# Weighted sums as four column tiles of 32, softmax denominators inverted in five operations, and GpSimd's splits, bias and memset at other places

## The chip, the cores and the metric

The kernel runs on one core of a Trainium2 chip. A core has a matrix engine (TensorE, "PE" in the rows; its weight loads are "PEld"), a vector engine (DVE), a scalar engine (ACT), GpSimd (POOL), a queue that issues transfers (SP), the on-chip memory SBUF and eight accumulation banks called PSUM. The engines run on their own and meet at semaphores. The metric is the device time of one execution in microseconds (us), lower is better.

## The reference

Four decoder layers run one after another on x of shape (2, 512, 128), each with self-attention, cross-attention to a context of 32 tokens, and a feed-forward part, each behind a layer norm. Layer 0 has 16 heads of width 8 and a causal mask and is done by code of its own. Layers 1 to 3 are alike, without a mask, and the change concerns their self-attention:

```python
q = (x @ wq).reshape(b, n, 16, 64); k = ...; v = ...
sim = einsum('bihd,bjhd->bhij', q, k) * 64 ** -0.5
attn = softmax(sim, axis=-1)
out = einsum('bhij,bjhd->bihd', attn, v).reshape(b, n, 1024)
x = out @ wo + bo + x
...
```

Behind it come cross-attention (`x = cross_attention(...) + bo2 + x`) and a gated feed-forward part (`h * gelu(gate)`), each with a bias row that is added to all tokens.

## The kernel before

Work on layers 1 to 3 goes batch by batch: six groups `g` (three layers by two batches). A group's self-attention is eight **couples** `c`, each of two heads of width 64 that lie on partitions 0 to 63 and 64 to 127. While the couples of group g run, the rest of group g-1 (output projection, cross-attention, feed-forward, the layer norm for the next layer) is slipped in between: the **tail**. Every engine has its own instruction list, written out by hand; a tail is a Python generator that yields places, and `fill.upto(n)` emits the pieces whose place is reached. Couple i of a group covers places 4i to 4i+3, so place 20 is the start of couple 5. The order on an engine is the order of the code; an instruction whose semaphore is not there holds up all behind it on that engine.

One couple, for four blocks `s` of 128 keys with 512 queries each:

- TensorE makes q, k and v (`project` and `values`), the row maxima (`row_max`, DVE reduces them, `turn_max` turns them) and the scores of block s, transposed, keys on partitions (`scores`).
- ACT takes the exponential of a block, 128x1024 for both heads, into `room` (`exps`).
- TensorE multiplies it with V into one PSUM bank, head 0 on partitions 0 to 63 and head 1 on 64 to 127 (`weighted`, L1974). Blocks 0 and 1 follow each other directly; block 2, then `denominators`, then block 3 follow each other one couple later.
- GpSimd adds the four blocks of exponentials (`key_sum`, L578 for the first two, L582 for the rest) into Psum, and TensorE sums that over the keys with a matrix of ones, in four column tiles of 32, for head e and half `half` of the queries (`denominators`, L1995). The first addition of a couple waits until the denominators before have been read, and the denominators wait for the last addition (`p_sum`).
- DVE turns the sums (`inverse_sums`), inverts them in eight operations of 32x8 into Lc (L1312), and spreads them (L1316); GpSimd multiplies (`normalise`, L596) into the rows that the output projection reads.

Some operands are split into a rounded high part and a remainder. ACT writes the high part of the next layer's q and k weights (`weights_hi`, L892) and GpSimd the remainder (`weights_lo`, L495), one pair of heads after each couple of a layer's second batch. GpSimd also writes the remainder of the layer norm's output (`hT_lo`, L490; the k projections of that batch's next layer wait for it), the numbers for a norm (`rstd_of`, L446 to L451), the bias rows (`bias_of`, L456), the scaling of the cross-attention's weights (L541, which TensorE waits for before it turns them, L1694) and, once per layer, a memset of 128x2048 (`zero_blocks`, L571) that ACT's `fold_context` waits for.

Of the kernel before, what the change touches and what calls it, by code (L numbers as in the profile page):

```python
# [6 lines left out]
B, T, C = 2, 512, 128  # L7
# [60 lines left out]
def decoder_stack_kernel(nc, x_in, ctx_t, tgt_mask, enc_mask, consts, w0_qk, w0, wk0, vec0, rows0,  # L68
# [13 lines left out]
    with ctx:  # L82
# [188 lines left out]

        def nth(h, n=1, i=0):
            return (h + B) * n + i + 1
# [11 lines left out]
        FIRST = -B  # L285
        FIRST_GATE_BANK = (F0, F1, M0, M0 + 1)
# [137 lines left out]
        def _(pool):  # L424
# [80 lines left out]
            def first_tail():  # L505
# [19 lines left out]
                yield 22  # L525
                pool.wait_ge(vec_loaded, 64)
                bias_of(ln_nth(h, ATTN), b, rl[:, 0, 0, :])

            def tail(h):
# [16 lines left out]
                bias_of(ln_nth(h, FF), b, ff_bias_row(h))  # L546
                if l + 1 < LOOP_LAYERS:
                    yield 20
                    rstd_of(ln_nth(h, ATTN), b)
                    yield 21  # L550
                    hT_lo(h + B)
                    yield 22
                    pool.wait_ge(vec_loaded, 32 * max(2, l + 2))
                    bias_of(ln_nth(h, ATTN), b, rl[:, (l + 1) % 2, 0, :])
# [13 lines left out]
            def zero_blocks(l):  # L568
                yield 22
# [56 lines left out]
            ahead = Filler(tail(-1), zero_blocks(0))  # L626
            for g in range(HALVES):
                l, b = layer_of(g), batch_of(g)
                fill = ahead if g == 0 else Filler(tail(g - 1), *([zero_blocks(l)] if b == 0 else []))
                for i in range(PAIRS):  # L630
# [15 lines left out]
                    if b == 1 and l + 1 < LOOP_LAYERS:  # L646
                        weights_lo(l + 1, i)
# [5 lines left out]
        def _(act):  # L653
# [308 lines left out]
            for g in range(HALVES):  # L962
                l, b = layer_of(g), batch_of(g)
                fill = ahead if g == 0 else Filler(tail(g - 1), *([fold_context(l)] if b == 0 else []))
                for i in range(PAIRS):
# [19 lines left out]
                    if b == 1 and l + 1 < LOOP_LAYERS:  # L985
                        weights_hi(l + 1, i)
# [6 lines left out]
        def _(dve):  # L993
# [95 lines left out]
            def first_tail():  # L1089
# [46 lines left out]
                dve.wait_ge(bias_added, ln_nth(h, CROSS))  # L1136
# [4 lines left out]
                dve.wait_ge(bias_added, ln_nth(h, FF))  # L1141
# [3 lines left out]
            def tail(h):  # L1145
# [8 lines left out]
                dve.wait_ge(bias_added, b + 1 if l < 0 else ln_nth(h - B, ATTN))  # L1154
# [36 lines left out]
                dve.wait_ge(bias_added, ln_nth(h, CROSS))  # L1191
# [19 lines left out]
                dve.wait_ge(bias_added, ln_nth(h, FF))  # L1211
# [18 lines left out]
            def last_tail():  # L1230
# [7 lines left out]
                dve.wait_ge(bias_added, ln_nth(h - B, ATTN))  # L1238
# [30 lines left out]
                dve.wait_ge(bias_added, ln_nth(h, CROSS))  # L1269
# [9 lines left out]
                dve.wait_ge(bias_added, ln_nth(h, FF))  # L1279
# [24 lines left out]
            def inverse_sums(c):  # L1304
# [3 lines left out]
                for own in range(4):  # L1308
                    e, half = own // 2, own % 2
                    first = Lt[32 * own:32 * own + 32, 0:T // 2].rearrange("p (n r) -> p n r", r=32)[:, :, 0]  # L1310
                    for j in (2 * e, 2 * e + 1):
# [920 lines left out]
```

## Time and profile before

| | |
|---|---|
| median of 3 runs | 1076.82 us (1074.39 to 1078.59) |
| the profiled execution | 1075.69 us, its span 1073.9 us |
| TensorE | 1003.3 us busy, 93% |
| DVE, ACT, GpSimd | 62%, 54%, 57% busy |
| mean granted clock of TensorE | 0.989 |

The profile is of one execution. The span runs from the first instruction to the last; the time has 1.8 us around it. The busy time of TensorE is a modelled one: matmuls overlap, so a matmul that waits in the array for one before it counts as busy. What a matmul costs is read from the starts of successive groups instead.

### The profile page before, as it was taken

Reading aid. Unit: us, or ns where it says so; the run is one execution under the profiler, and the core shown is the slowest. Engines: PE = TensorE matmul, PEld = TensorE weight load, DVE = VectorE, ACT = ScalarE, POOL = GpSimd, SP = SyncE. Lnnn points to the kernel's source line nnn. Section 1 sums busy time; section 2 is a strip of 40 time slices with the busy share of each in tenths; the row PEclk is TensorE's granted clock in tenths of the full one; section 3 lists DMA queues with packets and bytes.
Section 4 is the critical chain, followed back from the end, with each engine's and each line's share of the span. In section 5 each row is a group of like instructions: output and inputs, shape, how many; then the busy total and the mean of one; then the engine's idle time right before and its main releaser. Section 6 shows DMA issues by size and latency. Waiting matters only on the chain.

```text
span 1073.9 us, 16126 instructions
## 1 busy us (share of the span) xinstructions
PE 1003.3 (93%) x6020; PEld 575.1 (54%) x6020; DVE 670.2 (62%) x1450; ACT 583.0 (54%) x878; POOL 612.2 (57%) x522
## 2 busy tenths in 40 slices
PE   8899998799999999899999999998999999999978
PEld 5554655445555554455546565454654566455546
DVE  4865651567565676666765658666586656856452
ACT  3465645346665457554575545765457564665322
POOL 6324322266665767676666657658675576664621
PEclk9999999899999999999999999999999999999999
DMA  3240201000022000002001200000000000000000
GB/s 89 69 114 21 59 1 40 1 2 1 1 70 69 1 2 1 1 6 75 1 1 38 70 1 1 2 1 1 1 2 1 30 1 1 1 1 11 1 1 11
DMA packets 14078, 21.33 MB, mean 20 GB/s; under 512 B 1841, under 2 KB 11665, under 8 KB 13329
## 3 DMA queue, kind: packets, MB, share of 16 engines
q1 hardware_dynamic: 12848, 19.77, 6.1%
q8 instruction: 49, 0.80, 0.3%
q10 hardware_dynamic: 1056, 0.52, 0.2%
q14 instruction: 29, 0.23, 0.1%
q0 software_dynamic: 96, 0.00, 0.0%
HBM read 17.67 MB, written 0.52 MB: 17 GB/s over the span
## 4 chain that ended last, share of the span: by engine, by line
PE 56%; DVE 22%; POOL 8%; ACT 8%; issue 5%; DMA 1%; SPq 0%; POOLq 0%; ACTq 0%; DVEq 0%
PE ps L1974 10%; PE ps L1957 8%; DVE mcol L1295 5%; PE ps L1624 3%; DVE Lc L1312 3%; PE ps L1933 3%; POOL Psum L582 2%; PE ps L1761 2%; PE ps L1724 2%; ACT xhat L664 2%; PE ps L1886 2%; PE ps L1492 2%; PE ps L1919 2%; DVE stats L999 2%; PE ps L1728 2%
## 5 line engine op out<-in xcount | busy, mean ns | idle before, releaser
L1295 DVE TENSOR_REDUCE mcol<-ps 128x2 f32<-128x1024 f32 x192 | 233.0, 1214 | 140.7 <-PE ps L1933 139.5
L918 ACT ACTIVATE room<-ps 128x1024 f32<-128x1024 f32 x192 | 196.6, 1024 | 183.8 <-PE ps L1962 98.1
L582 POOL TENSOR_TENSOR Psum<-Psum,room 128x1024 f32<-128x1024 f32 x94 | 222.8, 2371 | 27.6 <-ACT room L918 24.7
L1974 PE MATMUL ps<-room,V 128*64 128x512 f32 x768 | 197.2, 614 | 0.0
L578 POOL TENSOR_TENSOR Psum<-room 128x1024 f32<-128x1024 f32 x48 | 113.4, 2363 | 118.5 <-PE ps L1995 101.8
L1957 PE MATMUL ps<-QK,KD 64*128 64x512 f32 x576 | 100.7, 427 | 5.4 <-ACT room L918 5.1
L1957 PE MATMUL ps<-QK 64*128 64x512 f32 x576 | 103.9, 411 | 0.0
L1974 PEld LDWEIGHTS ps<-room,V 128*64 128x64 f32 x768 | 42.5, 135 | 80.2 <-issue 75.0
L1933 PE MATMUL ps<-QK 64*128 64x512 f32 x384 | 84.1, 432 | 1.3 <-DVE QM L1299 0.9
L1312 DVE RECIPROCAL Lc<-O_l 32x8 f32<-32x8 f32 x384 | 74.8, 195 | 12.1
L596 POOL TENSOR_TENSOR room<-O_l,spread 128x512 f32<-128x512 f32 x47 | 60.2, 1280 | 22.9 <-issue 18.6
L1957 PEld LDWEIGHTS ps<-QK 64*128 64x128 f32 x576 | 51.1, 186 | 37.9 <-issue 28.8
L703 ACT ACTIVATE room<-ps 128x1024 f32<-128x1024 f32 (+2 forms) x48 | 42.4, 883 | 51.1 <-PE ps L1480 51.0
L1957 PEld LDWEIGHTS ps<-QK,KD 64*128 64x128 f32 x576 | 46.9, 186 | 37.2 <-ACT room L918 23.4
L1919 PEld LDWEIGHTS ps<-room,hT 128*128 128x128 f32 x384 | 49.0, 197 | 29.3 <-issue 28.7
L924 ACT ACTIVATE O_l<-ps 128x512 f32<-128x512 f32 x48 | 28.6, 596 | 64.3 <-PE ps L1974 64.3
L664 ACT ACTIVATE xhat<-x,shift,rstd 128x128 f32<-128x128 f32 x96 | 39.5, 483 | 41.0 <-POOL shift L451 41.0
L1919 PE MATMUL ps<-room,hT 128*128 128x128 f32 x384 | 54.7, 287 | 6.2 <-DVE O_l L1306 4.6
L446 POOL TENSOR_TENSOR veps<-mv,eps 128x4 f32<-128x4 f32 x24 | 4.8, 201 | 95.4 <-DVE mv L1004 95.4
L1886 PE MATMUL ps<-hTh,Wh 128*128 128x512 f32 x96 | 48.0, 500 | 7.0 <-ACT V L911 3.4
L470 POOL TENSOR_TENSOR pool_pad<-mhalf 128x1 f32<-128x1 f32 x32 | 6.2, 193 | 82.5 <-ACT room L703 82.5
L588 POOL TENSOR_TENSOR QK<-K_step,KD 128x384 fp32r<-128x384 f32 x48 | 48.4, 1009 | 3.9 <-ACT KD L903 3.9
(243 smaller groups left out, 1886.8 us busy)
## 6 DMA issues: line engine op xcount, KB each, us to landing
wraw<-in_w_attn SPq DMA_DIRECT2D x3, 1024.0 KB, 6.1
wx<-in_w_cross SPq DMA_DIRECT2D x3, 1024.0 KB, 7.8
room<-in_w_attn SPq DMA_DIRECT2D x3, 1024.0 KB, 5.8
wc<-in_w_ctx SPq DMA_DIRECT2D x3, 768.0 KB, 6.0
wf<-in_w_ff SPq DMA_DIRECT2D x3, 768.0 KB, 7.3
QK<-hTl SPq DMA_DIRECT2D x32, 64.0 KB, 2.0
wqk<-in_w_qk SPq DMA_DIRECT2D x8, 129.0 KB, 2.3
wf<-in_w SPq DMA_DIRECT2D x1, 768.0 KB, 7.3
```

Source lines behind the costliest of these rows:

```text
L578: pool.tensor_tensor(Psum[:, :, :], Pt[:, c % 2, 0, :, :], Pt[:, c % 2, 1, :, :], ALU.add)\
L582: ins = pool.tensor_tensor(Psum[:, :, :], Psum[:, :, :], Pt[:, c % 2, s, :, :], ALU.add)
L596: pool.tensor_tensor(On[:, c % PAIRS, :], Osb, spread[:, :], ALU.mult).then_inc(o_norm, 1)
L664: ins = act.activation(xhat[:, n % TB, :], x[:, n, :], ACT.Identity, bias=shift[:, n:n + 1], scale=rstd[:, n:n + 1])
L918: act.activation(Pt[:, c % 2, s, :, :], ps[:, S0:S0 + 2, :], ACT.Exp, scale=SCALE).then_inc(s_exp, 1)
L1295: dve.tensor_reduce(mcol[:, :, t], ps[:, M0:M0 + 2, :], X, ALU.max, negate=True).then_inc(d_max, 1)
L1312: dve.reciprocal(Lc[32 * j:32 * j + 32, half * 8:half * 8 + 8], first).then_inc(l_rec, 1)
L1886: pe.matmul(ps[:, X_BANK, :], Wh[:, i, own], hTh[:, cols], start=True, stop=False)
L1919: mm = pe.matmul(ps[:, X_BANK, t * C:(t + 1) * C], hT[:, tokens_of(b, t)], of_v(l, i), start=True, stop=True)
L1933: mm = pe.matmul(ps[:, M0 + e, :], q[own, QHI, t * 128:(t + 1) * 128], q[own, KHI, :], start=True, stop=True)
L1957: mm = pe.matmul(ps[:, S0 + e, :], k_part[own, :], q[own, q_part, :], start=n + s == 0, stop=n == 2 and s > 0, skip_group_check=True)
L1974: mm = pe.matmul(ps[own, O_BANK, :], V[:, c % 2, s, own], Pt[:, c % 2, s, e, :], start=s == 0, stop=s == TB - 1)
```

## The change

There are four edits. **(1)** `weighted` issues four matmuls of 32 output partitions for each block instead of two of 64; tiles j = 0 and 1 stream the same exponentials of head 0, tiles 2 and 3 those of head 1. **(2)** `inverse_sums` inverts all 128 rows into both column halves at once, waits for that, and then writes the four quarters that belong to the other row block: five operations instead of eight. **(3)** The pairs of weights are split after couples 1, 3, 4 and 5 (three, two, one and two of them, `NEXT_WEIGHTS`) instead of one after each couple, on ACT and GpSimd alike. **(4)** On GpSimd the bias row of self-attention is added a group later at place 17 instead of place 22, `hT_lo` moves from place 21 to 22, that is from ahead of couple 5's additions to behind the first of them, and the memset from place 22 to the start of place 20, ahead of the norm. `bias_nth` counts the additions in their new order for DVE's waits.

```diff
+        def bias_nth(h, part):
+            if h == FIRST and part != ATTN:
+                return B + part
+            return 3 * h + (13, 8, 9)[part]
...
+        NEXT_WEIGHTS = ((), (0, 1, 2), (), (3, 4), (5,), (6, 7), (), ())
...
                 hT_lo(0)
-                yield 22
-                pool.wait_ge(vec_loaded, 64)
-                bias_of(ln_nth(h, ATTN), b, rl[:, 0, 0, :])
...
                 yield 14.5
                 bias_of(ln_nth(h, FF), b, ff_bias_row(h))
+                yield 17
+                pool.wait_ge(vec_loaded, 32 * max(2, layer_of(h - 1) + 2))
+                bias_of(ln_nth(h - 1, ATTN), batch_of(h - 1), rl[:, (layer_of(h - 1) + 1) % 2, 0, :])
                 if l + 1 < LOOP_LAYERS:
                     yield 20
                     rstd_of(ln_nth(h, ATTN), b)
-                    yield 21
+                    yield 22
                     hT_lo(h + B)
-                    yield 22
-                    pool.wait_ge(vec_loaded, 32 * max(2, l + 2))
-                    bias_of(ln_nth(h, ATTN), b, rl[:, (l + 1) % 2, 0, :])
...
             def zero_blocks(l):
-                yield 22
+                yield 20
                 pool.wait_ge(fo_ready, nth(2 * l - 1))
                 pool.memset(late[:, 0:4 * T], 0.0).then_inc(zeroed_b, 1)
...
-                fill = ahead if g == 0 else Filler(tail(g - 1), *([zero_blocks(l)] if b == 0 else []))
+                fill = ahead if g == 0 else Filler(*([zero_blocks(l)] if b == 0 else []), tail(g - 1))
...
                     if b == 1 and l + 1 < LOOP_LAYERS:
-                        weights_lo(l + 1, i)
+                        for pair in NEXT_WEIGHTS[i]:
+                            weights_lo(l + 1, pair)
...
-                        weights_hi(l + 1, i)
+                        for pair in NEXT_WEIGHTS[i]:
+                            weights_hi(l + 1, pair)
...
-                dve.wait_ge(bias_added, ln_nth(h, CROSS))
+                dve.wait_ge(bias_added, bias_nth(h, CROSS))
...
-                for own in range(4):
-                    e, half = own // 2, own % 2
-                    first = Lt[32 * own:32 * own + 32, 0:T // 2].rearrange("p (n r) -> p n r", r=32)[:, :, 0]
-                    for j in (2 * e, 2 * e + 1):
-                        dve.reciprocal(Lc[32 * j:32 * j + 32, half * 8:half * 8 + 8], first).then_inc(l_rec, 1)
-                dve.wait_ge(l_rec, 8 * (c + 1))
+                first = Lt[:, 0:T // 2].rearrange("p (n r) -> p n r", r=32)[:, :, 0]
+                dve.reciprocal(Lc.rearrange("p (h n) -> p h n", h=2), first.unsqueeze(1).to_broadcast([128, 2, T // 64]))\
+                   .then_inc(l_rec, 1)
+                dve.wait_ge(l_rec, 5 * c + 1)
+                for j in range(4):
+                    other = j + 1 if j % 2 == 0 else j - 1
+                    half = other % 2
+                    dve.reciprocal(Lc[32 * j:32 * j + 32, half * 8:half * 8 + 8], first[32 * other:32 * other + 32, :])\
+                       .then_inc(l_rec, 1)
+                dve.wait_ge(l_rec, 5 * (c + 1))
...
                 pe.wait_ge(s_exp, 4 * c + s + 1)
-                for e in range(2):
-                    own = slice(D * e, D * e + D)
-                    mm = pe.matmul(ps[own, O_BANK, :], V[:, c % 2, s, own], Pt[:, c % 2, s, e, :],
+                for j in range(4):
+                    own = slice(32 * j, 32 * j + 32)
+                    mm = pe.matmul(ps[own, O_BANK, :], V[:, c % 2, s, own], Pt[:, c % 2, s, j // 2, :],
                                    start=s == 0, stop=s == TB - 1)
```

On TensorE, at the second half of a couple, block 2 of the weighted sums, the denominators and block 3 stand in a row (then the values of the next couple). Before:

```order
L1933 MATMUL ps<-QK 128x512 x2
L1974 MATMUL ps<-room,V 64x512 x2
L1995 MATMUL ps<-Psum,ones_c 32x256 x4
L1974 MATMUL ps<-room,V 64x512 x2
L1919 MATMUL ps<-room,hT 128x128 x4
```

And in the changed program, whose line numbers are a little higher:

```order
L1942 MATMUL ps<-QK 128x512 x2
L1983 MATMUL ps<-room,V 32x512 x4
L2004 MATMUL ps<-Psum,ones_c 32x256 x4
L1983 MATMUL ps<-room,V 32x512 x4
L1928 MATMUL ps<-room,hT 128x128 x4
```

Nothing moved; the three groups in the middle now all have tiles of 32 output partitions. (A float32 matmul of this list is two entries in the trace.)

On GpSimd, from the end of couple 4 to the end of couple 5 in the second batch of a layer (Wl is the remainder of weights, veps to shift the norm, hTl the remainder of the norm's output, Psum the additions, room the normalised rows, x the bias). Before:

```order
L495 TENSOR_TENSOR Wl<-wraw,Wh 128x256
L446 TENSOR_TENSOR veps<-mv,eps 128x4
L447 TENSOR_TENSOR less<-mv,minus 128x4
L449 TENSOR_TENSOR rstd<-veps,mhalf 128x4
L451 TENSOR_TENSOR shift<-less,rstd 128x4
L490 TENSOR_TENSOR hTl<-hT,hTh 128x512
L578 TENSOR_TENSOR Psum<-room 128x1024
L596 TENSOR_TENSOR room<-O_l,spread 128x512
L588 TENSOR_TENSOR QK<-K_step,KD 128x384
L456 TENSOR_TENSOR x<-x,rl 128x512
L582 TENSOR_TENSOR Psum<-Psum,room 128x1024 x2
```

After:

```order
L501 TENSOR_TENSOR Wl<-wraw,Wh 128x256
L452 TENSOR_TENSOR veps<-mv,eps 128x4
L453 TENSOR_TENSOR less<-mv,minus 128x4
L455 TENSOR_TENSOR rstd<-veps,mhalf 128x4
L457 TENSOR_TENSOR shift<-less,rstd 128x4
L581 TENSOR_TENSOR Psum<-room 128x1024
L599 TENSOR_TENSOR room<-O_l,spread 128x512
L591 TENSOR_TENSOR QK<-K_step,KD 128x384
L496 TENSOR_TENSOR hTl<-hT,hTh 128x512
L585 TENSOR_TENSOR Psum<-Psum,room 128x1024 x2
L501 TENSOR_TENSOR Wl<-wraw,Wh 128x256 x2
```

The remainder hTl went behind three operations, and the bias is gone from here. In a layer's first batch the memset, which stood behind the bias, is gone from here as well and stands ahead of veps.

On GpSimd, from couple 1 to the start of couple 2 in the second batch of a layer (late is the cross-attention's weights). Before:

```order
L588 TENSOR_TENSOR QK<-K_step,KD 128x384
L582 TENSOR_TENSOR Psum<-Psum,room 128x1024 x2
L495 TENSOR_TENSOR Wl<-wraw,Wh 128x256
L541 TENSOR_TENSOR late<-late,crec 128x512 x4
```

After:

```order
L591 TENSOR_TENSOR QK<-K_step,KD 128x384
L585 TENSOR_TENSOR Psum<-Psum,room 128x1024 x2
L501 TENSOR_TENSOR Wl<-wraw,Wh 128x256 x3
L544 TENSOR_TENSOR late<-late,crec 128x512 x4
```

Two more splits stand ahead of the scaling of the cross-attention's weights.

## Rows read from the trace of the kernel before

**Rows 1.** Window of the couples: us; busy PE, PEld, DVE, ACT, POOL; clock

```profile
204.00:1025.00 821.00, 788.52 (x4783) 437.01 (x4784) 539.83 (x1134) 468.99 (x703) 533.77 (x369) 0.99 0.04 13
```

**Rows 2.** Lines of TensorE: busy us, mean ns, idle us before, what ended it

```profile
L1919 PE MATMUL ps<-room,hT 128*128 128x128 f32 x384 | 54.7, 287 | 6.2 <-DVE O_l L1306 4.6 <-DVE QK L1290 0.8 <-DVE K_step L1286 0.7
L1886 PE MATMUL ps<-hTh,Wh 128*128 128x512 f32 x96 | 48.0, 500 | 7.0 <-ACT V L911 3.4 <-DVE K_step L1286 2.7 <-POOL hTl L490 0.8
...
L1939 PE MATMUL ps<-cst,mcol 128*68 128x128 f32 x48 | 13.8, 288 | 6.8 <-DVE mcol L1295 4.9
```

**Rows 3.** Waits: engine and line, for what: us in total, times, longest us

```profile
PE ps L1995 <- POOL Psum L582: 8.2, 5, 2.7
```

**Rows 4.** Timeline of TensorE: start us, us from first start to last end

```profile
418.51 1.08 PE L1974 MATMUL ps<-room,V 128*64 128x512 f32 x4
419.52 0.64 PE L1995 MATMUL ps<-Psum,ones_c 128*32 128x256 f32 x8
420.09 1.08 PE L1974 MATMUL ps<-room,V 128*64 128x512 f32 x4
421.10 1.99 PE L1724 MATMUL ps<-hT,wf 128*128 128x512 f32 x4
...
428.88 1.94 PE L1974 MATMUL ps<-room,V 128*64 128x512 f32 x8
```

**Rows 5.** Timeline of TensorE in layer 0: tiles of 32, 512 then 384 columns

```profile
97.38 1.71 PE L1492 MATMUL ps<-room 128*32 128x512 f32 x16
```

**Rows 6.** Timeline of GpSimd, couple 5 of a second batch

```profile
443.34 1.28 POOL L490 TENSOR_TENSOR hTl<-hT,hTh 128x512 fp32r<-128x512 f32 x1 [4.89 <-ACT hT L673]
444.57 2.38 POOL L578 TENSOR_TENSOR Psum<-room 128x1024 f32<-128x1024 f32 x1
...
449.10 1.30 POOL L456 TENSOR_TENSOR x<-x,rl 128x512 f32<-128x512 f32 x1
450.36 4.88 POOL L582 TENSOR_TENSOR Psum<-Psum,room 128x1024 f32<-128x1024 f32 x2
```

**Rows 7.** Timelines of ACT and TensorE around that couple

```profile
440.03 1.00 ACT L918 ACTIVATE room<-ps 128x1024 f32<-128x1024 f32 x1
...
451.54 1.08 PE L1974 MATMUL ps<-room,V 128*64 128x512 f32 x4
```

**Rows 8.** Window behind the wait that ends this couple, columns as in rows 1

```profile
456.00:459.40 3.40, 3.40 (x12) 1.79 (x11) 2.72 (x10) 0.60 (x1) 2.60 (x2) 0.51 0.00 0
```

**Rows 9.** Timeline of couple 5 of a first batch

```profile
570.20 0.69 DVE L1149 TENSOR_TENSOR x<-ps,x 128x512 f32<-128x512 f32 x1 [3.76 <-PE ps L1761]
572.29 0.20 POOL L446 TENSOR_TENSOR veps<-mv,eps 128x4 f32<-128x4 f32 x1 [4.50 <-DVE mv L1004]
585.93 1.81 POOL L571 MEMSET late<- 128x2048 f32 x1
```

**Rows 10.** Timeline of DVE: inversion and spread; an inversion of 128x16

```profile
368.40 1.77 DVE L1312 RECIPROCAL Lc<-O_l 32x8 f32<-32x8 f32 x8
370.21 0.71 DVE L1316 STREAM_TRANSPOSE spread<-Lc 128x512 f32<-128x512 f32 x1
...
383.46 0.25 DVE L1174 RECIPROCAL crec<-csum 128x16 f32<-128x16 f32 x1
```

**Rows 11.** Timeline from couple 1 to couple 2 of a second batch

```profile
379.01 0.73 POOL L495 TENSOR_TENSOR Wl<-wraw,Wh 128x256 fp32r<-128x256 f32 x1
379.70 1.04 POOL L541 TENSOR_TENSOR late<-late,crec 128x512 f32<-128x512 f32 x1
381.19 0.63 PE L1694 MATMUL ps<-cst,late 128*128 128x128 f32 x4 [0.25 <-DVE late L1163]
```

**Rows 12.** Timeline: the split behind couple 0; GpSimd's wait in couple 4

```profile
363.70 0.40 ACT L892 ACTIVATE Wh<-wraw 128x256 fp32r<-128x256 f32 x1
365.06 0.74 PE L1957 MATMUL ps<-QK,KD 64*128 64x512 f32 x4 [0.56 <-ACT room L918]
...
420.34 2.35 POOL L578 TENSOR_TENSOR Psum<-room 128x1024 f32<-128x1024 f32 x1 [4.70 <-PE ps L1995]
```

More of the change, by code:

```diff
@@ L625, in _ @@
             key_steps_lo(0)
-            ahead = Filler(tail(-1), zero_blocks(0))
+            ahead = Filler(zero_blocks(0), tail(-1))
             for g in range(HALVES):
                 l, b = layer_of(g), batch_of(g)
-                fill = ahead if g == 0 else Filler(tail(g - 1), *([zero_blocks(l)] if b == 0 else []))
+                fill = ahead if g == 0 else Filler(*([zero_blocks(l)] if b == 0 else []), tail(g - 1))
                 for i in range(PAIRS):
@@ L1140, in first_tail @@
                 dve.wait_ge(fo_ready, nth(h))
-                dve.wait_ge(bias_added, ln_nth(h, FF))
+                dve.wait_ge(bias_added, bias_nth(h, FF))
                 add_rows().then_inc(ff_added, 1)
@@ L1153, in tail @@
                 dve.wait_ge(op_ready, nth(h))
-                dve.wait_ge(bias_added, b + 1 if l < 0 else ln_nth(h - B, ATTN))
+                dve.wait_ge(bias_added, b + 1 if l < 0 else bias_nth(h - B, ATTN))
                 add_rows().then_inc(o_done, 1)
@@ L1190, in tail @@
                 dve.wait_ge(co_ready, nth(h, TB, TB - 1))
-                dve.wait_ge(bias_added, ln_nth(h, CROSS))
+                dve.wait_ge(bias_added, bias_nth(h, CROSS))
                 add_rows().then_inc(c_added, 1)
@@ L1210, in tail @@
                 dve.wait_ge(fo_ready, nth(h))
-                dve.wait_ge(bias_added, ln_nth(h, FF))
+                dve.wait_ge(bias_added, bias_nth(h, FF))
                 add_rows().then_inc(ff_added, 1)
@@ L1237, in last_tail @@
                 dve.wait_ge(op_ready, nth(h))
-                dve.wait_ge(bias_added, ln_nth(h - B, ATTN))
+                dve.wait_ge(bias_added, bias_nth(h - B, ATTN))
                 add_rows().then_inc(o_done, 1)
@@ L1268, in last_tail @@
                 dve.wait_ge(co_ready, nth(h, TB, TB - 1))
-                dve.wait_ge(bias_added, ln_nth(h, CROSS))
+                dve.wait_ge(bias_added, bias_nth(h, CROSS))
                 add_rows().then_inc(c_added, 1)
@@ L1278, in last_tail @@
                 dve.wait_ge(fo_ready, nth(h))
-                dve.wait_ge(bias_added, ln_nth(h, FF))
+                dve.wait_ge(bias_added, bias_nth(h, FF))
                 add_rows().then_inc(ff_added, 1)
```

## The prediction

> **What bounds the kernel now.** I cut the span into layer 0, the 48 couples and the last tail, since the change touches only the second. The couples take 821.0 us, and in them TensorE is busy for 788.5, DVE for 540, GpSimd for 534, ACT for 469 [rows 1]. So TensorE sets the pace, and the other engines matter only where TensorE waits for them. The idle time ahead of TensorE's lines tells where that is: 6.8 us ahead of the turn of the maxima, 4.9 of them put on DVE's reduction; 6.2 ahead of the values, mostly for DVE's transpose of the sums; 7.0 ahead of the projections, half of it for ACT's copy of V [rows 2]. The list of waits adds 8.2 us in only five places, where the denominators wait for GpSimd's last addition [rows 3]. These are the places that edits 2, 3 and 4 can reach. Edit 1 works on TensorE's own time, and that is read from starts in the timeline, since the busy time counts a matmul that stands in the array behind another.
>
> **Edit 1, four column tiles.** Eight entries of `weighted` (two blocks) end 1.94 us after the first starts, four end after 1.08 [rows 4]. So a block streams for 0.86 us, and the 0.22 left over is the way in and out. From the start of block 2 to the start of the denominators is 1.01 us, from there to block 3 is 0.57, from there to the next work 1.01 [rows 4]. The denominators stream half as many columns, 0.43. Each of the three thus costs about 0.15 beyond its streaming (1.01 - 0.86, 0.57 - 0.43, 1.01 - 0.86), although all three lie side by side: the middle one has tiles of 32 columns, the outer ones of 64. I take that price to belong to the change of tile width, because two blocks of one width follow each other at 0.86 without it [rows 4].
>
> Do four tiles of 32 stream as fast as two of 64? Layer 0 has such a burst: a block of 512 and one of 384 columns, sixteen entries, in 1.71 us [rows 5]. At the rate of two tiles it would be 0.86 + 0.75 x 0.86 + 0.22 = 1.73. So they do, and their way in and out costs no more. With the change, block 2, denominators and block 3 are one burst, and two of the three prices go: 2 x 0.145 = 0.29 us in each couple, 48 x 0.29 = 13.9 us. Blocks 0 and 1 stay one burst and gain nothing. Not all of it stays: where TensorE next waits for DVE's transpose or ACT's V anyway [rows 2], it arrives 0.15 earlier and waits 0.15 longer. I estimate two such couples in each of the six groups, 12 x 0.15 = 1.8 us. I take **12.1 us**. Bounds: 0, if the price is not the width's; 13.9, if nothing is absorbed.
>
> The page on TensorEngine Tiling (Array Packing) of the Trainium skill speaks against this edit: its section on performance considerations gives every matmul an overhead of some 60 cycles and advises against splitting what is small already. The change adds 384 matmuls, 768 entries of the trace; at 2.4 GHz an estimate by that figure is 19.2 us, more than the edit's gain. The sixteen entries of [rows 5] do not show it.
>
> **Edit 4, GpSimd's order.** In couple 5 of a second batch GpSimd stood idle for 4.89 us for the layer norm's output before it could write hTl, and the additions queued behind that [rows 6]. Their input had been there: ACT's exponential of block 1 ended at 440.03 + 1.00 = 441.03 [rows 7]. In the new order the first addition, the normalising and the remainder of the keys (444.57 to 449.10, 4.53 us) start at 441.03 and end at 445.6, when hT is long there (443.34). Then hTl takes 444.57 - 443.34 = 1.23, to 446.8, and the two additions 4.88, to 451.7 [rows 6]. The bias, 1.26, is gone from here. TensorE starts block 2 at 451.54 [rows 7] and is ready for the denominators 0.9 later, at 452.4. So the wait, 2.7 at its longest [rows 3], goes, with 0.7 us to spare. In a first batch the memset, 1.81, leaves as well; the spare time is larger there. At its new place the memset starts when TensorE has finished the feed-forward rows (570.20, when DVE adds them) and ends at 572.0, before GpSimd gets the statistics at 572.29, for which it idled 4.50 us [rows 9]. The bias at place 17 lies in the 4.70 us that GpSimd waits in couple 4 [rows 12]; its next reader, DVE's addition, comes in the following group. I count all five waits as gone: 8.2 us [rows 3]. Behind the longest of them the granted clock was 0.51 for 3.4 us, the lower level of 1.2 GHz, after TensorE's idle [rows 8]; that cost another 3.4 / 2 = 1.7. Together **9.9 us**. Bounds: 0, if another operation makes the last addition late; 9.9.
>
> **Edit 2, inversions.** Eight operations took 1.77 us, 0.22 each [rows 10]. The new ones are one of 128x16, 0.25 by another of that size, a wait for it (the spread starts 0.04 after the last inversion, so 0.04), and four of 0.22: 1.17. DVE gains 0.60 us in each couple, 29 in all. On the path lies only what TensorE waits for the reduction that DVE does next, the 4.9 us of [rows 2], 0.1 on the mean of 48 turns and so within reach of 0.6. I take **5 us**. Bounds: 0, where the scores behind the turn would have waited for ACT anyway; 6.8, the whole idle time there.
>
> **Edit 3, splits.** Behind couple 0 of a second batch, ACT's rounding of weights (0.40) stands ahead of an exponential for which TensorE then waited 0.56 [rows 12]. It moves away, at most 2 x 0.40 gained; I take **0.6 us**, since operations on ACT overlap a little. Behind couple 1 there are now three splits. On GpSimd one of them runs from 379.01, the first scaling 0.69 later, for 1.04; TensorE turns the result at 381.19 [rows 11]. With 2 x 0.69 = 1.38 more the scaling ends at 382.1, and TensorE waits until then: 1.0 us, in two groups, **-2.0 us**. Bounds: 0 to -2.8. The splits behind couples 3 to 5 come where GpSimd waits (the 4.70 us of [rows 12]) or behind the additions.
>
> **The sum.** 12.1 + 9.9 + 5 + 0.6 - 2.0 = 25.6 us. The profiled execution took 1075.7; that gives 1050.1. It lay 1.1 below the median of the runs, so against that median I forecast **1051 us**, 2.4% faster.
>
> **Rivals.**
>
> - *The price is not the width's.* If each group of matmuls pays its 0.15 whatever stands ahead (for its semaphore, or its first weight load), edit 1 gives nothing: 1051 + 12 = 1063. For it: no row shows two different groups of one width side by side except the two blocks. Against it: those two have different weights and a semaphore as well, and pay nothing.
> - *GpSimd is late again.* The 0.7 us to spare in a second batch is thin. If the additions in couple 5 end later than TensorE in all five places, edit 4 gives nothing: 1061. Against it: in the first batches the memset and the bias are gone from ahead of the additions, 3.1 us more.
> - *Four tiles are slower than two, and the kernel is slower.* Here tiles 0 and 1 stream the same exponentials, as tiles 2 and 3 do; in layer 0 every tile has its own. If two tiles on one stream took turns, each of the 192 blocks would take 0.86 longer: +165, about 1203 with the rest of the sum. It decides from 25.6 / 192 = 0.13 us a block on. Against it: only that the rows show no such cost with four streams. A fixed cost for every added entry would be the same rival in small: at 0.13 us a block, that is 0.03 for each of four added entries, the gain is gone. [rows 5] bound it: sixteen entries came out within 0.02 us of the estimate.
>
> By the skill's 60 cycles the kernel would come to some 1070, since the 19.2 us eat most of the sum; by [rows 5] I give that one chance in fifty, inside the third rival.
>
> **Chances and range.** The forecast's mechanism 0.75; the first rival 0.10; the second 0.08; both together (1073) 0.02; the third 0.05. The forecast's own spread: if nothing is absorbed (+1.8), the turn's whole idle goes (+1.8), and the new wait of edit 3 is hidden (+2.0), it is 1045; and of the 32 us that TensorE was not busy in the couples [rows 1] the sum uses about 15, so that a part of the rest, some 5, may close up as well: 1040. To the other side the first two rivals reach 1063. **Range 1040 to 1064.** A measurement of this kernel can tell about 0.5%, 5.4 us, from no change. Faster by more than that 0.93, the same 0.03, slower 0.04.
>
> **What would show it.** Right: from block 2 to the work behind block 3, 2.30 us instead of 2.59, with 0.86 and 0.43 between the starts; no wait of the denominators for GpSimd, and no lower clock in the couples; the five inversions in 1.2 us, and little idle time ahead of the turn; a new wait of some 1 us ahead of the turn of the cross-attention's weights in two groups. Wrong: still 0.15 between block 2, denominators and block 3; steps of more than 0.86 in a block; a last addition that ends behind block 2; new idle time ahead of scores that wait for ACT, which would mean that ACT's chain of exponentials sets the pace once TensorE is quicker.

## The result and the profile after

The changed kernel took 1048.81 us, median of four runs (1047.41 to 1051.68), beside 1076.69 for the kernel before (four runs, 1074.39 to 1078.59). The ratio is 0.9738, 95% interval 0.972 to 0.9755: 2.6% faster. The profiled execution took 1047.41, its span 1045.7, that is 28.2 less than before. Line numbers are higher now: `weighted` L1983, `denominators` L2004, the values L1928, the projections L1895, the turn of the maxima L1948, the turn of the cross-attention's weights L1703.

Window of the couples, its ends moved as far as the first and the last couple moved; columns as in [rows 1]:

```profile
202.40:998.70 796.30, 769.77 (x5553) 441.13 (x5553) 518.00 (x995) 468.93 (x703) 535.99 (x370) 0.99 0.04 13
```

The couples are 24.7 us shorter than in [rows 1]. The other 3.5 of the 28.2 us lie where the edits change little or nothing: 1.6 in layer 0, whose work is the same, and 1.9 behind the couples. Layer 0 differs that much from execution to execution: in the fourteen traces of this document the first couple, measured as for the tables below, starts between 205.7 and 209.7 us. TensorE has 770 more entries in the couples, the new tiles, and yet 18.8 us less of busy time. DVE has 21.8 us less, GpSimd 2.2 more, ACT the same.

TensorE's lines, columns as in [rows 2]:

```profile
L1928 PE MATMUL ps<-room,hT 128*128 128x128 f32 x384 | 54.3, 286 | 8.2 <-DVE O_l L1311 7.3 <-DVE QK L1295 0.8
L1895 PE MATMUL ps<-hTh,Wh 128*128 128x512 f32 x96 | 47.9, 498 | 8.5 <-ACT V L915 4.9 <-DVE K_step L1291 2.7 <-POOL hTl L496 0.8
L2004 PE MATMUL ps<-Psum,ones_c 128*32 128x256 f32 x384 | 29.5, 379 | 0.0
L1703 PE MATMUL ps<-cst,late 128*128 128x128 f32 x96 | 14.6, 275 | 3.3 <-POOL late L544 2.5 <-DVE late L1168 0.8
L1948 PE MATMUL ps<-cst,mcol 128*68 128x128 f32 x48 | 13.1, 273 | 2.0 <-DVE mcol L1300 2.0
```

The denominators wait for nothing; before, they lost the 8.2 us of [rows 3]. The turn lost 6.8 us [rows 2] and now 2.0. The values and the projections wait longer than before, 8.2 and 8.5 us instead of 6.2 and 7.0: TensorE comes earlier, and what they wait for does not. At L1703 there is a new wait for GpSimd.

Timeline of TensorE in the stretch of [rows 4]:

```profile
414.61 1.06 PE L1983 MATMUL ps<-room,V 128*32 128x512 f32 x8
415.49 0.61 PE L2004 MATMUL ps<-Psum,ones_c 128*32 128x256 f32 x8
415.92 1.04 PE L1983 MATMUL ps<-room,V 128*32 128x512 f32 x8
416.89 1.98 PE L1733 MATMUL ps<-hT,wf 128*128 128x512 f32 x4
...
424.68 1.92 PE L1983 MATMUL ps<-room,V 128*32 128x512 f32 x16
```

From start to start it is 0.88, 0.43 and 0.97, together 2.28 us; before it was 1.01, 0.57 and 1.01, together 2.59. The two inner prices are gone. Two blocks of four tiles end after 1.92 us, two blocks of two tiles after 1.94 [rows 4].

Timelines of DVE, GpSimd and TensorE, the counterparts of [rows 10], [rows 11] and [rows 6], in this order:

```profile
365.04 0.25 DVE L1314 RECIPROCAL Lc<-O_l 128x16 f32<-128x16 f32 x1
365.33 0.87 DVE L1320 RECIPROCAL Lc<-O_l 32x8 f32<-32x8 f32 x4
...
375.50 2.12 POOL L501 TENSOR_TENSOR Wl<-wraw,Wh 128x256 fp32r<-128x256 f32 x3
377.59 1.04 POOL L544 TENSOR_TENSOR late<-late,crec 128x512 f32<-128x512 f32 x1
378.68 0.66 PE L1703 MATMUL ps<-cst,late 128*128 128x128 f32 x4 [1.25 <-POOL late L544]
...
436.90 2.38 POOL L581 TENSOR_TENSOR Psum<-room 128x1024 f32<-128x1024 f32 x1 [2.67 <-ACT room L922]
...
441.45 1.28 POOL L496 TENSOR_TENSOR hTl<-hT,hTh 128x512 fp32r<-128x512 f32 x1
442.69 4.92 POOL L585 TENSOR_TENSOR Psum<-Psum,room 128x1024 f32<-128x1024 f32 x2
...
448.20 0.61 PE L2004 MATMUL ps<-Psum,ones_c 128*32 128x256 f32 x8
```

The five inversions take 365.33 + 0.87 - 365.04 = 1.16 us instead of 1.77. Three splits now stand ahead of the scaling that TensorE waits 1.25 us for. In couple 5 GpSimd no longer waits ahead of hTl (4.89 us before), only 2.67 us for ACT's exponential ahead of the first addition; the last addition ends at 442.69 + 4.92 = 447.61, 0.59 ahead of the denominators at 448.20.

### The profile page after: what moved, and what is told of

Its sections match the earlier page's. It is cut to its first block, busy times and chain, and to the rows that moved or that the text cites. A ratio compares the mean times of both kernels' runs of the same rounds, so it can differ in the third digit from the quotient of the medians.

```text
span 1045.7 us, 17518 instructions
## 1 busy us (share of the span) xinstructions
PE 982.0 (94%) x6788; PEld 577.8 (55%) x6788; DVE 646.4 (62%) x1306; ACT 582.9 (56%) x878; POOL 613.2 (59%) x522
## 4 chain that ended last, share of the span: by engine, by line
PE 69%; DVE 11%; ACT 10%; POOL 5%; issue 3%; DMA 1%; SPq 0%; POOLq 0%; DVEq 0%; ACTq 0%
PE ps L1983 12%; PE ps L1966 11%; PE ps L1942 4%; PE ps L1928 4%; PE ps L1633 4%; ACT xhat L668 3%; PE ps L1895 3%; ACT room L922 2%; PE ps L1770 2%; POOL rstd L455 2%; PE ps L1733 2%; PE ps L1501 2%; DVE stats L1004 2%; PE ps L1489 2%; PE ps L1464 2%
## 5 line engine op out<-in xcount | busy, mean ns | idle before, releaser
L1983 PE MATMUL ps<-room,V 128*32 128x512 f32 x1536 | 193.3, 598 | 0.0
L1983 PEld LDWEIGHTS ps<-room,V 128*32 128x32 f32 x1536 | 40.2, 109 | 70.0 <-issue 61.5
L1928 PEld LDWEIGHTS ps<-room,hT 128*128 128x128 f32 x384 | 48.8, 196 | 31.3 <-issue 31.3
L1928 PE MATMUL ps<-room,hT 128*128 128x128 f32 x384 | 54.3, 286 | 8.2 <-DVE O_l L1311 7.3
L1895 PE MATMUL ps<-hTh,Wh 128*128 128x512 f32 x96 | 47.9, 498 | 8.5 <-ACT V L915 4.9
L915 ACT ACTIVATE V<-ps 128x512 f32<-128x512 f32 x48 | 28.5, 594 | 39.9 <-PE ps L1928 39.9
```

The lines of the kernel that those rows point to most:

```text
L1895: pe.matmul(ps[:, X_BANK, :], Wh[:, i, own], hTh[:, cols], start=True, stop=False)
L1928: mm = pe.matmul(ps[:, X_BANK, t * C:(t + 1) * C], hT[:, tokens_of(b, t)], of_v(l, i), start=True, stop=True)
L1983: mm = pe.matmul(ps[own, O_BANK, :], V[:, c % 2, s, own], Pt[:, c % 2, s, j // 2, :], start=s == 0, stop=s == TB - 1)
```

## The experiments

To see single edits I also took, from each trace, the start of the first matmul of every couple that subtracts the maxima (L1962 before, L1971 after), and from it the length of each couple. The tables below give length minus that of the same couple before, in us. The changed kernel, in its groups 1 (a second batch) and 4 (a first batch):

```
couple      0      1      2      3      4      5      6      7
group 1  -0.30  -0.62  -0.03  -0.36  -0.30  -0.03  -4.67  -0.63
group 4  -0.29  -0.33  -0.59  -0.36  -0.32  -0.02  -1.63  -0.63
```

### Edit 1 alone, and the width the other way round

The kernel before with the new `weighted`:

```diff
-                for e in range(2):
-                    own = slice(D * e, D * e + D)
-                    mm = pe.matmul(ps[own, O_BANK, :], V[:, c % 2, s, own], Pt[:, c % 2, s, e, :],
+                for j in range(4):
+                    own = slice(32 * j, 32 * j + 32)
+                    mm = pe.matmul(ps[own, O_BANK, :], V[:, c % 2, s, own], Pt[:, c % 2, s, j // 2, :],
```

> The kernel before with edit 1 alone (four column tiles of 32). By the theory the price of 0.15 us belongs to a change of tile width, so two of three prices go in each couple: from block 2 to the work behind block 3 2.30 us instead of 2.59, and 9 to 13 us off the time (about 1065), a little under the 13.9 of 48 couples since some couples wait for DVE or ACT behind it, and without edit 2 more of them do. If the price is not the width's: no change (1077). If two tiles on one stream take turns: some 165 us slower.

Measured: 1070.46 us (1069.27 to 1074.02), ratio 0.9933 (0.9912 to 0.9954) to 1077.55, so 7.1 us less, under the 9 to 13 that were expected.

Next, the weighted sums left in two tiles of 64, and the denominators put in two tiles of 64 as well. This sums one half of the queries only and leaves the other out, so it streams as long as before with half the matmuls:

```diff
-                    for j in range(4):
-                        e, half = j // 2, j % 2
-                        mm = pe.matmul(ps[32 * j:32 * j + 32, X_BANK, 0:T // 2], ones_c[:, 0:32],
-                                       part[:, e, half * (T // 2):(half + 1) * (T // 2)],
+                    for e in range(2):
+                        mm = pe.matmul(ps[64 * e:64 * e + 64, X_BANK, 0:T // 2], ones_c[:, 0:64],
+                                       part[:, e, 0:T // 2],
```

> The kernel before with two column tiles of 64, as it was, but the denominators in two tiles of 64 as well instead of four of 32, over as many columns: they sum the first half of the queries only and leave out the second, so the output is not the reference's. All three groups then have one width, 64. By the theory this gains as much as the four tiles do, 9 to 13 us, though no weighted sum is touched. If the gain came from four tiles being loaded or streamed faster than two, or the price belongs to each group whatever its width: no change (1077).

Measured: 1070.2 us (1067.87 to 1072.17), ratio 0.9931 (0.9915 to 0.9948): as much as the four tiles gain, and under the 9 to 13 as well. And the same edit in the changed kernel, where it makes the widths unlike again:

> The changed kernel (four tiles of 32) with the denominators in two tiles of 64, which sum the first half of the queries only and leave out the second. The widths are then 32, 64, 32. By the theory both prices come back: 2.59 us from block 2 to the work behind block 3, and 10 to 14 us more than the changed kernel, 1060 or a little more. If the gain was in the four tiles themselves: as the changed kernel, 1049.

Measured: 1057.87 us (1057.42 to 1061.47), 9.1 more than the changed kernel (8.6 by the two ratios, 0.9818 and 0.9738), where 10 to 14 were expected. Timelines of TensorE, first the kernel before with denominators of 64, then the changed kernel with them:

```profile
415.72 1.08 PE L1974 MATMUL ps<-room,V 128*64 128x512 f32 x4
416.62 0.60 PE L1994 MATMUL ps<-Psum,ones_c 128*64 128x256 f32 x4
417.06 1.03 PE L1974 MATMUL ps<-room,V 128*64 128x512 f32 x4
418.01 1.98 PE L1724 MATMUL ps<-hT,wf 128*128 128x512 f32 x4
```

```profile
418.05 1.06 PE L1983 MATMUL ps<-room,V 128*32 128x512 f32 x8
419.05 0.65 PE L2003 MATMUL ps<-Psum,ones_c 128*64 128x256 f32 x4
419.63 1.07 PE L1983 MATMUL ps<-room,V 128*32 128x512 f32 x8
420.62 1.98 PE L1733 MATMUL ps<-hT,wf 128*128 128x512 f32 x4
```

With one width the steps are 0.90, 0.44, 0.95 = 2.29; with two they are 1.00, 0.58, 0.99 = 2.57, whichever of the groups has which. So the price belongs to the change of width. The page TensorEngine Tiling (Array Packing) of the Trainium skill says in its section on tiling modes that changing the mode drains TensorE, while changing the tile does not; it gives no figure. The traces agree, and here a pair of changes costs 0.28 to 0.31 us. The cost for each matmul that the prediction weighed against this edit is not seen: the kernel with edit 1 has 768 entries more than the one before, the kernel with denominators of 64 has 196 fewer, and their times are 0.3 us apart. By the 60 cycles that the same page of the Trainium skill gives for each matmul, in its section on performance considerations, an estimate of that distance at 2.4 GHz would be 964 x 25 ns = 24 us.

In both kernels with one width in the place of two, the full gain of 0.3 shows in three couples of eight only (the table below has those of edit 1).

### Edit 2 alone, and edits 1 and 2 together

The kernel before with the five inversions, as the diff ahead of the prediction shows them:

> The kernel before with edit 2 alone (five inversions instead of eight). The inversions shrink from 1.77 to some 1.2 us and the idle time ahead of the turn of the maxima nearly goes (4.9 us on DVE's reduction). If that wait lies on the path, 4 to 5 us off, about 1072. The rival: in most couples the scores behind the turn wait for ACT's exponential or the shorter wait is part of a pair, and TensorE gains less than 3 us; edit 2 is then worth its 5 us only with edit 1, which alone turned 3 us into a longer wait ahead of that turn (4.9 to 7.9 us).

Measured: 1067.73 us (1066.98 to 1069.78), ratio 0.9912 (0.9898 to 0.9925) to 1077.56: 9.8 us less (8.1 to 11.0 by the interval), where 4 to 5 were expected and 6.8 was the upper bound in the prediction. Its trace shows where: couples 2, 3 and 7 are together 1.2 to 1.3 us shorter in each of groups 0 to 4, so about 7.4 in six groups as an estimate. The rest of the 9.8 is not pinned to a place; layer 0, which the edit doesn't touch, was 1.3 us shorter in this execution too. With both:

> The kernel before with edits 1 and 2. By the theory that edit 1's time went into longer waits for DVE's reduction, the two together give more than the sum of each alone: some 15 us off, about 1062, with 0.3 us less in nearly every couple and 0.6 in those that waited ahead of the turn. If edit 1 alone lost its time elsewhere: the sum of the two, 10 us or so.

Measured: 1059.43 us (1057.96 to 1062.29), ratio 0.9827 (0.9811 to 0.9843): 18.1 us less, where some 15 were expected. Couples of group 4 with edit 1, edit 2, and both:

```
couple      0      1      2      3      4      5      6      7
edit 1   -0.30  -0.24  +0.01   0.00  -0.32  -0.03  +0.04  -0.16
edit 2   -0.01   0.00  -0.60  -0.36   0.00  -0.01  +0.28  -0.29
both     -0.29  -0.33  -0.59  -0.35  -0.31  -0.03  -0.41  -0.59
```

Alone, edit 1 gains nothing in couples 2, 3 and 5 and half of it in 7; edit 2 gains where DVE was late for TensorE. Couple 5 stays: there the projection waits for ACT's V. Couple 6 holds the wait for GpSimd; there and at the turn of the maxima edit 1 loses what it gains in the couple. That edit 2 makes the couple longer is the clock's doing: with edit 2 alone TensorE ran at the lower level there, from ahead of block 2 until just ahead of the denominators, columns as in [rows 1]:

```profile
857.10:860.50 3.40, 3.40 (x14) 1.35 (x13) 1.23 (x1) 2.62 (x4) 3.02 (x2) 0.53 0.00 0
```

A fall of 3.4 us stands in couple 6 of its groups 1 to 3 as well, and with edit 1 alone in those of groups 0 to 3. With both edits it stands in groups 1 and 3 only, so part of what the two seem to be worth more together than apart is the clock's. Free of it is couple 7: 0.16 and 0.29 alone, 0.59 together.

Waits for the maxima, first in the kernel before, then with edit 2 alone; PEld is the weight load of the turn. Columns: engine and line, for what, us in total, times, longest.

```profile
PEld ps L1939 <- DVE mcol L1295: 20.5, 43, 1.8
PE ps L1939 <- DVE mcol L1295: 4.9, 8, 1.3
```

```profile
PEld ps L1943 <- DVE mcol L1295: 9.2, 37, 1.8
PE ps L1943 <- DVE mcol L1295: 2.0, 2, 1.3
```

The prediction used the 4.9 us. The time that edit 2 gained lies between that and the 20.5 - 9.2 = 11.3 us by which the weight load's waits fell. The matmul's idle time starts at the modelled end of the matmul before it, so part of a short wait counts as TensorE's busy time: ahead of the turns of couples 3 and 7 of group 4, which gain 0.36 and 0.29, the list for the kernel before has no wait of the matmul, but 0.57 and 0.55 of its weight load.

### Edit 4 alone, and all but edit 4

The kernel before with GpSimd's new order (bias at place 17, hTl behind the first addition, memset at place 20):

> The kernel before with edit 4 alone (GpSimd's remainder, bias and memset at their new places). By the theory the five waits of the denominators for GpSimd go, 8.2 us, and the spell at the lower clock behind one of them, up to 1.7: 8 to 11 us off, about 1067. If the additions are late all the same: no change, with the idle time still ahead of the denominators.

Measured: 1067.46 us (1067.25 to 1068.31), ratio 0.9901 (0.9886 to 0.9916): 10.1 us less. The denominators' line:

```profile
L1997 PE MATMUL ps<-Psum,ones_c 128*32 128x256 f32 x384 | 30.7, 391 | 0.0
```

No couple but 6 changes by more than 0.03 in groups 1 to 4: there it is -4.05 and -2.73 in second batches, -1.02 and -1.00 in first ones (and -1.00 in group 0). The -4.05 is the couple that held the spell at the lower clock [rows 8]; it lost 2.7 us to the wait, as did the couple with -2.73. The changed kernel without this edit:

> The changed kernel without edit 4: bias, hT_lo and memset where they were before the change. Theory: edit 4 is worth the same in company as alone (10.1 us), as it removes a wait of another engine than the other three edits: 1058 to 1060, with 7 to 9 us of idle time ahead of the denominators in five places. Rival: a quicker TensorE only waits longer for GpSimd where GpSimd is the later, so that the time saved by the other edits in those couples is lost as well: 1061 to 1064.

Measured: 1060.02 us (1058.67 to 1061.55), ratio 0.9827 (0.9811 to 0.9843): 11.2 more than with it, or 9.6 by the two ratios to the kernel before (0.9827 and 0.9738), so the time does not decide between the theories. The denominators wait 7.4 us in this trace. Over groups 0 to 4, couple 6 is longer by 1.55, 4.50, 1.21, 4.45 and 1.22 than in the changed kernel, together 12.9, where edit 4 alone had gained 9.8 there. So the rival holds in part: what the other edits gain ahead of this wait, they lose in it. But of these 3.1 us 1.7 lie in group 3, where the clock behind the wait was at its lower level for 3.4 us, as in the kernel before it was in group 1 only.

### Edit 3: taken away, and put one couple later

The changed kernel with one split after each couple, as before:

> The changed kernel without edit 3: one pair of weights split after each couple. Theory: the edit's new wait and its gains cancel but for some tenths: couple 2 of the groups 1 and 3 shorter by 0.6 each, couples 0 and 1 there longer by 0.3 each, so 1047 to 1050, no difference that can be told. Rival, the sum of the prediction: 1.4 faster than with the edit, 1047.4, all of it in couple 2. What tells them apart is the time of single couples in the trace, not the time.

Measured: 1049.74 us (1046.53 to 1050.66), ratio 0.9726 (0.9707 to 0.9744) to 1078.88. Next, the changed kernel with its first three splits behind couple 2:

```diff
-        NEXT_WEIGHTS = ((), (0, 1, 2), (), (3, 4), (5,), (6, 7), (), ())
+        NEXT_WEIGHTS = ((), (), (0, 1, 2), (3, 4), (5,), (6, 7), (), ())
```

> The changed kernel with the first three splits behind couple 2 instead of couple 1, where GpSimd is idle for the next statistics. By the theory the wait of 1.4 us ahead of the turn of the cross-attention's weights falls back to the 0.4 that it was before, in two groups: 2 us less, 1047. If DVE or ACT holds TensorE behind that place anyway: less than 1 us, not to be told from 1049.

Measured: 1048.67 us (1044.03 to 1051.06), ratio 0.9729 (0.9708 to 0.975). By time neither can be told from the changed kernel. The couples of group 1 tell them apart:

```
couple               0      1      2      3
all edits        -0.30  -0.62  -0.03  -0.36
without edit 3   -0.28  -0.35  -0.61  -0.33
one couple later -0.31  -0.60  -0.63  -0.29
```

Edit 3 gains 0.3 in couple 1 and loses 0.6 in couple 2, in two groups of six: a loss of some 0.6 us on the whole. Put a couple later it keeps the gain and has no loss.

### What is left: two orders that made it slower

Two of the larger waits left are for DVE's turn of the sums (7.3 us) and for ACT's V (4.9). The first can be taken away by turning the sums ahead of the tail's pieces on DVE; the piece with the norm's statistics, place 12, goes behind that turn, to 12.5:

```diff
+                    if c >= 1:
+                        turn_sums(c - 1)
                     fill.upto(n + 0.5)
                     if c >= 1:
-                        inverse_sums(c - 1)
+                        inverse_rest(c - 1)
...
-                yield 12
+                yield 12.5
                 dve.wait_ge(co_ready
```

This was run on the kernel with the later splits:

> The kernel of the run with the first splits behind couple 2, and DVE turns the sums ahead of the tail's pieces in couples 2 and 3 (and ahead of the addition of the cross-attention's rows, place 12.5 for 12). TensorE waited there for the turned sums ahead of the values, 7.3 us in all in the changed kernel. If that wait lies on the path: 4 to 7 us less than the run beside it, 1041 or so. If the later addition holds up the norm ahead of the feed-forward part instead: no gain, with idle time ahead of the turn of the norm's rows.

Measured: 1073.3 us (1070.41 to 1076.63), ratio 0.9961 (0.9947 to 0.9974): 25 us slower than without it. Couple 3 of the groups 1 to 5 is 4.4 us longer than before the change. TensorE's lines, and ACT and TensorE in couple 3 of group 1:

```profile
L1933 PE MATMUL ps<-room,hT 128*128 128x128 f32 x384 | 54.2, 286 | 0.8 <-DVE QK L1295 0.8
L1900 PE MATMUL ps<-hTh,Wh 128*128 128x512 f32 x96 | 49.6, 517 | 27.9 <-ACT V L915 24.3 <-DVE K_step L1291 2.7 <-POOL hTl L496 0.8
```

```profile
408.38 1.65 ACT L668 ACTIVATE xhat<-x,shift,rstd 128x128 f32<-128x128 f32 x4 [2.75 <-POOL shift L457]
409.94 0.57 ACT L915 ACTIVATE V<-ps 128x512 f32<-128x512 f32 x1
...
410.65 0.76 PE L1900 MATMUL ps<-hTh,Wh 128*128 128x512 f32 x1 [3.47 <-ACT V L915]
```

The values no longer wait for the turned sums. But GpSimd gets the statistics, and ACT the shift made of them, later: ACT's normalising waits 2.75 us for it, and V's copy stands behind that on ACT. The wait for V is not the whole loss. While TensorE waited, the granted clock fell, and it stayed at the lower level for 6.8 us in couple 3 of groups 1 to 5 (3.4 in group 0). The window in group 1, columns as in [rows 1]:

```profile
409.60:416.40 6.80, 5.75 (x24) 3.42 (x28) 2.30 (x3) 4.62 (x8) 6.80 (x5) 0.50 0.00 0
```

In the kernel beside it TensorE waited 1.10 us for the turned sums in this couple and 0.26 for V. The 3.47 us are thus 2.1 more, of 4.7 by which the couple is longer than there; the remaining 2.6 lie within the 6.8 / 2 = 3.4 us that the lower clock can cost.

To test the order on ACT, two kernels have V's copy ahead of those pieces, without and with the early turn:

```diff
-                    fill.upto(n + 1)
                     if c + 1 < COUPLES:
                         v_out(c + 1)
+                    fill.upto(n + 1)
```

> The changed kernel with NEXT_WEIGHTS shifted by one couple for its first three pairs, as in the run before it, and with one swap on ACT: in every couple the copy of V (L915) stands ahead of the pieces of the tail that have place 4i+1, not behind them. Theory: the 5.0 us that TensorE waited ahead of the projections for ACT's V (mostly couple 5, where the edits' gain was absorbed) come from the order on ACT, since the norm's rows stand ahead of the copy and wait for the statistics; with the swap that idle time falls to under 1 us and the time to 1044 to 1046. Rival: V's values themselves come late, or the norm's rows become late behind V; then the idle time stays or moves to the k projections, and the time is 1048 to 1051, as without the swap.

> As a_v_first, and DVE turns the sums ahead of the tail's pieces, as in the run that was 25 us slower than the changed kernel. Theory: that loss came from ACT's order (24.3 us ahead of the q projection on ACT's V, since the norm's rows of place 13 stood ahead of V and waited for later statistics); with the swap the 24.3 us fall to under 2, the 8 us ahead of the values stay away, and the time is 1038 to 1045. Rival: the loss came from DVE's pieces of the tail being late for TensorE in themselves; then couple 3 of every group stays about 4 us longer, at another line, and the time is over 1065.

Measured: 1062.05 us (1060.33 to 1064.34), ratio 0.9842 (0.9826 to 0.9858), and 1075.42 (1070.77 to 1077.26), ratio 0.9971 (0.9952 to 0.9989). Both theories of a gain fell. TensorE's lines, first of the changed kernel, then with the swap alone, then with both:

```profile
L1966 PE MATMUL ps<-QK,KD 64*128 64x512 f32 x576 | 101.5, 430 | 5.7 <-ACT room L922 4.7
```

```profile
L1966 PE MATMUL ps<-QK,KD 64*128 64x512 f32 x576 | 101.8, 431 | 18.1 <-ACT room L922 17.2
...
L1895 PE MATMUL ps<-hTh,Wh 128*128 128x512 f32 x96 | 48.9, 509 | 3.2 <-DVE K_step L1291 2.5 <-POOL hTl L496 0.7
```

```profile
L1971 PE MATMUL ps<-QK,KD 64*128 64x512 f32 x576 | 102.3, 433 | 18.0 <-ACT room L922 17.1
...
L1900 PE MATMUL ps<-hTh,Wh 128*128 128x512 f32 x96 | 48.3, 503 | 3.6 <-DVE K_step L1291 2.7 <-POOL hTl L496 0.7 <-DVE QK L1295 0.2
...
L1953 PE MATMUL ps<-cst,mcol 128*68 128x128 f32 x48 | 13.6, 283 | 11.3 <-DVE mcol L1300 10.8
```

The wait for V is gone in both, so the cause named for it was right. In its place the scores wait 17 us for ACT's exponentials, 4.7 in the changed kernel. ACT, with the swap alone, in couple 4 of group 1:

```profile
424.85 0.60 ACT L915 ACTIVATE V<-ps 128x512 f32<-128x512 f32 x1 [2.18 <-PE ps L1928]
425.46 1.28 ACT L823 ACT_TABLE_LOAD   x1
426.76 1.27 ACT L823 ACTIVATE late<-ps,vl 128x512 f32<-128x512 f32 x2
428.05 1.28 ACT L922 ACT_TABLE_LOAD   x1
429.34 1.02 ACT L922 ACTIVATE room<-ps 128x1024 f32<-128x1024 f32 x1
```

ACT now waits 2.18 us for the values with nothing to do, and then runs the tail's piece between two table loads, 3.83 us, ahead of the next exponential. In the old order that piece stood ahead of V and filled the wait. Couple 5 gains 0.1 from the swap, but couple 3 of group 1 loses 0.3 and couple 4 goes from 0.3 shorter to 1.5 longer than before the change. Why the kernel with both is no better than the early turn alone is answered only in part: its V wait went, 10.8 us at the maxima's turn and 17.1 at the scores came. Couple 3, 4.4 us longer than before with the early turn alone, is 0.7 longer in group 1 and 2.0 to 2.3 in groups 2 to 5, where the clock was at its lower level for 3.4 us; couple 4 is 1.5 longer. Which piece on DVE makes the maxima late there was not tried.

## Why the prediction was right

Forecast were 1051 us, within 1040 to 1064; measured 1048.81. The mechanisms were the ones that it named; three of its sizes were off.

- **Edit 1 (12.1 forecast).** The price belongs to the change of width, shown from both sides. 2.30 us were forecast for the stretch, 2.28 measured. Alone the edit brought 7.1 us, and beside edit 2 it added 18.1 - 9.8 = 8.3. The term that was mis-sized is the one on what is absorbed: "two such couples in each of the six groups", 0.15 each. It is the whole 0.29 and three couples of eight (2, 3 and 5) beside edit 2, more without it: 3 x 6 x 0.29 = 5.2, and 13.9 - 5.2 = 8.7.
- **Edit 2 (5 forecast, at most 6.8).** 9.8 alone, about 7.4 of it placed in single couples. The step that failed is "On the path lies only what TensorE waits for the reduction", read from the idle time of the matmul. The operations cost what was said (1.16 us, 1.17 forecast); the turn's wait was larger than its row. The two misses have opposite signs, 8.3 for 12.1 and 9.8 for 5. That they cancel, with 17.1 forecast for edits 1 and 2 together and 18.1 measured, is luck.
- **Edit 4 (9.9 forecast).** 10.1 alone, 9.6 to 11.2 beside the others. All five waits went, the lower clock behind the longest with them (4.05 - 2.73 = 1.3 us, 1.7 forecast), and the spare time is 0.59 us where 0.7 was worked out.
- **Edit 3 (-1.4 on balance).** The new wait came where it was put and at 1.25 us in each of two groups (1.0 forecast), but the couple lost only 0.6, since TensorE had waited 0.25 there for DVE's `late` anyway [rows 11] and now came 0.3 earlier. On balance some -0.6 us, too little for the time to show.
- **The sum** was 25.6; measured are 27.9 between the medians, and 7.1 + 9.8 + 10.1 = 27.0 from the three edits alone. The prediction put all of it into the couples; these are 24.7 shorter in the trace, with the lower clock below in them.
- **Rivals.** The first fell with the steps of 0.90 and 0.44 between unlike groups of one width. The second: no wait of the denominators. The third: a block of four tiles that share two streams costs no more than one of two (1.92 us and 1.94 for two blocks). The time given for it, 1203, does not come out of its terms: 1051 + 165 is 1216.
- **"No lower clock in the couples"** did not hold. There are two spells, both in group 0. The first had its counterpart in the kernel before; windows of that kernel and of the changed one:

```profile
200.00:210.20 10.20, 7.96 (x28) 5.27 (x30) 6.80 (x15) 1.85 (x3) 0.00 (x0) 0.50 0.01 2
```

```profile
205.80:212.60 6.80, 6.56 (x25) 4.05 (x21) 5.57 (x15) 3.44 (x5) 1.02 (x1) 0.50 0.01 2
```

The first couple starts at 207.3 before and at 205.7 now, so the spell lay mostly in layer 0 and lies in couple 0 now. The second spell, in couple 1, has no counterpart. Timeline of TensorE there:

```profile
225.22 1.12 PE L1690 MATMUL ps<-Gm,hT 128*128 128x512 f32 x2
226.27 1.12 PE L1692 MATMUL ps<-room,ones_r 1*128 1x512 f32 x2
227.32 1.13 PE L1690 MATMUL ps<-Gm,hT 128*128 128x512 f32 x2
228.38 1.12 PE L1692 MATMUL ps<-room,ones_r 1*128 1x512 f32 x2
229.43 1.88 PE L1928 MATMUL ps<-room,hT 128*128 128x128 f32 x8
```

The eight entries of L1928 took 1.16 us at this place in the kernel with later splits, and 1.88 here. Couples 0 and 1 of group 0 are 1.39 and 1.12 longer than before. The kernel with later splits has the same work up to couple 2 of group 0 and starts that couple 2.4 us earlier: so much the changed kernel lost in this execution against that one.

## What to carry to other kernels

Matmul groups that follow each other on TensorE should have one tile width: here a group of another width in between cost 0.3 us for each couple, and splitting the wider tiles to match cost nothing. A short wait of TensorE can be missing from the idle time ahead of the matmul; the weight load's row in the list of waits shows it, here as an upper bound, and starts show what it cost. A gain of tenths in one stage can be absorbed at the next wait, and comes out when another edit takes that wait away. An order on ACT or DVE that ends the wait with the largest row can lay open a larger one behind it. And before a couple's gain or loss is put down to an edit, its granted clock should be looked at: several of them here were the clock's.

## What the runs showed of the hardware

The granted clock fell to the lower of its two levels, 1.2 GHz, with no idle time of TensorE right ahead of it. Windows of the changed kernel around the rows above, the clock third from the right:

```profile
228.00:229.00 1.00, 1.00 (x4) 0.29 (x2) 0.82 (x2) 0.00 (x0) 1.00 (x2) 1.00 0.00 0
230.00:231.00 1.00, 1.00 (x7) 1.00 (x5) 0.00 (x0) 0.00 (x0) 0.00 (x0) 0.50 0.00 0
```

What ran ahead of it were eight entries in 4.2 us, four of them over a single input partition. The same eight stand in the kernel before and in the one with later splits, where the work behind them ran at full speed. So the order alone does not make the spell. It was there in five of the fourteen traces (the changed kernel, edit 1 alone, edits 1 and 2, the early turn without the swap, and the one without edit 3), and the eight entries of the values behind took 1.80 to 1.92 us in these and 1.16 in the other nine. The same five differ from the others in the spell before it: in these the clock had been low for 6.8 us from 205.8 to 208.2 us on, in couple 0, in the other nine for 10.2 or 13.7 us from 198.2 to 200.0 on. What ties the two was not tried.
